# A Perceiver layer: the attention mask as a row of the stacked score operands, and the stack copies issued by the sync engine in one order with the weight loads

**Profile.** The page is one execution under the profiler, slowest core; times in us unless marked ns, Lnnn a source line. Parts: engine busy times, 40 slices in busy tenths (PEclk is TensorE's granted clock), DMA queues, the critical chain, the costliest instruction groups (busy, mean ns, idle before and its releaser), DMA issues.

```text
span 3543.3 us, 56011 instructions
## 1 busy us (share of the span) xinstructions
PE 3418.6 (96%) x19904; PEld 2936.0 (83%) x19904; DVE 2055.3 (58%) x3568; ACT 1706.7 (48%) x3681; POOL 1362.8 (38%) x1454
## 2 busy tenths in 40 slices
PE   7999999999999999989999999999999999999899
PEld 6888888888878778777878888888888787877777
DVE  5555566555562478874265555665555625788732
ACT  4444444444443477773344444444444435677632
POOL 5333344434342344353153434344343423444421
PEclk9999999999999999999999999999999999999999
DMA  3111111101112211012220101111111112011121
GB/s 112 43 43 37 39 42 32 52 27 51 30 40 63 69 28 40 22 34 84 74 78 27 53 27 45 35 37 48 33 48 33 42 54 78 19 40 25 43 60 39
DMA packets 65823, 161.59 MB, mean 46 GB/s; under 512 B 21456, under 2 KB 21456, under 8 KB 64656
## 3 DMA queue, kind: packets, MB, share of 16 engines
q1 hardware_dynamic: 59136, 135.77, 12.7%
q0 software_dynamic: 6544, 23.91, 2.7%
HBM read 138.68 MB, written 8.39 MB: 42 GB/s over the span
## 4 chain that ended last, share of the span: by engine, by line
PE 83%; DVE 10%; ACT 3%; POOL 3%; issue 2%; DMA 0%; ACTq 0%; SPq 0%; DVEq 0%; POOLq 0%
PE ring L1319 68%; PE ring L1339 6%; PE scores L1319 4%; PE ring L1590 3%; DVE arena L1243 3%; DVE nms L954 2%; DVE nm L952 2%; PE scores L1571 1%; PE scores L1573 1%; POOL hT_lo L473 1%; ACT probs L686 1%; POOL probs L489 1%; DVE res L948 1%; POOL arena L473 1%; DVE arena L919 1%
## 5 line engine op out<-in xcount | busy, mean ns | idle before, releaser
L1319 PE MATMUL ring<-w_hi,arena 128*128 128x512 f32 x2176 | 739.3, 399 | 29.0 <-POOL arena L615 13.6
L456 POOL TENSOR_TENSOR w_lo<-w_raw,w_hi 128x1024 fp32r<-128x1024 f32 (+1 forms) x224 | 507.6, 2269 | 357.9 <-ACT w_hi L664 357.9
L489 POOL TENSOR_SCALAR probs<-probs,rc 128x256 f32<-128x256 f32 (+1 forms) x768 | 411.0, 550 | 405.6 <-DVE rc L958 405.3
L473 POOL TENSOR_TENSOR arena<-tmp,arena 128x512 fp32r<-128x512 f32 x160 | 210.6, 1316 | 900.8 <-ACT arena L681 900.8
L686 ACT ACTIVATE probs<-scores,nms 128x257 f32<-128x257 f32 (+1 forms) x768 | 411.4, 541 | 257.4 <-DVE nms L954 252.2
L1319 PEld LDWEIGHTS ring<-w_hi,arena 128*128 128x128 f32 x2176 | 413.4, 190 | 119.5 <-issue 16.6
L1319 PE MATMUL ring<-hT_hi,w_hi 128*128 128x512 f32 (+1 forms) x1280 | 474.3, 371 | 7.2 <-POOL w_lo L456 3.7
L1319 PE MATMUL ring<-hT_lo,w_hi 128*128 128x512 f32 (+1 forms) x1280 | 471.5, 368 | 0.0
L1319 PE MATMUL ring<-hT_hi,w_lo 128*128 128x512 f32 (+1 forms) x1280 | 471.4, 368 | 0.0
L1319 PE MATMUL ring<-w_lo,arena 128*128 128x512 f32 x1088 | 430.8, 396 | 0.0
L948 DVE TENSOR_TENSOR res<-ring,res 128x512 f32<-128x512 f32 x416 | 285.1, 686 | 234.1 <-PE ring L1319 227.1
(11 more groups left out here) (95 smaller groups left out, 6545.0 us busy)
## 6 DMA issues: line engine op xcount, KB each, us to landing
w_raw<-wsets SPq DMA_DIRECT2D x208, 512.0 KB, 3.6
vr_raw<-vrows SPq DMA_DIRECT2D x52, 256.0 KB, 3.9
arena<-arena POOLq DMA_DIRECT2D x32, 256.0 KB, 3.1
res<-x SPq DMA_DIRECT2D x16, 256.0 KB, 3.9
latents<-res POOLq DMA_DIRECT2D x4, 1024.0 KB, 4.8
arena<-arena POOLq DMA_DIRECT2D x32, 128.0 KB, 2.2
res<-latents POOLq DMA_DIRECT2D x4, 1024.0 KB, 7.0
out<-res SPq DMA_DIRECT2D x16, 256.0 KB, 2.0
```

Source lines behind the costliest of these rows:

```text
L456: ins = g.tensor_tensor(W[1][:, lo:lo + width], w_raw[:, lo:lo + width], f32(W[0][:, lo:lo + width]), ALU.subtract)
L473: g.tensor_tensor(dst_lo, src, f32(dst_hi), ALU.subtract).then_inc(tmp_done, 1)
L489: ins = g.tensor_scalar(dst[:, q, :], dst[:, q, :], rc[:, j, q:q + 1], 1.0, ALU.mult, ALU.mult)
L1319: ins = t_.matmul(dst, lhs[a], rhs[b], start=(k == 0), stop=(k == n - 1))
```

**Old kernel.**

| | before |
|---|---|
| time, median of 3 runs | 3541.81 us (3541.14 to 3543.07) |
| the profiled execution's own time | 3545.18 us |
| its span | 3543.3 us |
| mean granted TensorE clock | 0.987 |
| TensorE matmul / weight load busy | 3418.6 us (96%) / 2936.0 us (83%) |
| VectorE busy | 2055.3 us (58%) |
| ScalarE busy | 1706.7 us (48%) |
| GpSimd busy | 1362.8 us (38%) |
| chain that ended last, by engine | TensorE 83%, VectorE 10%, ScalarE 3%, GpSimd 3%, issue 2% |
| layer-1 attention, score matmuls | from 1217 to about 1570 us, and from about 2990 to 3330 us |

**Reference program.**

```python
# layer 1; x is the context (256 tokens), latents come from layer 0 (256 tokens)
h = jnp.concatenate([x, latents], axis=1)
q = (latents @ q_w + q_b).reshape(b, k_len, NH, DH)             # NH = 16, DH = 32
kv = (h @ kv_w + kv_b).reshape(b, p + k_len, NH, DH, 2)
kmat, v = kv[..., 0], kv[..., 1]
attn = jnp.einsum('bkhd,bnhd->bhkn', q, kmat) / DH
full_mask = jnp.concatenate([attention_mask.astype(bool), jnp.ones((b, k_len), bool)], axis=-1)
attn = jnp.where(full_mask[:, None, None, :], attn, -jnp.inf)   # masks only the 256 context keys
attn = softmax(attn)
attn_out = jnp.einsum('bhkn,bnhd->bkhd', attn, v).reshape(b, k_len, H) @ out_w + out_b + latents
out = rmsnorm(attn_out, postnorm_w)
return gelu(out @ mlp_w1 + mlp_b1) @ mlp_w2 + mlp_b2 + latents
```

**Patch.** The mask becomes row 96 of the k stack, and row 96 of the q stack is ones, so the score matmul contracts over 97 rows and the matmul of one row is gone. GpSimd sets the ones and the zeros of these rows by memset, once in each half. VectorE makes the mask row in place, the sync engine copies it into `mask_row` once in each half, and for each four heads a third DMA copies the batch entry's 256 mask values into row 96 of the k stack. The three copies are issued by the sync engine, in the order of `L1_PLAN`, between the weight loads of that stretch, whose places are written out too. The stacks move within the arena: one tile of q and of k for each group of four heads instead of one for both.

```diff
-        lq, at = take([arena], 2 * LW, (2, 4, SEQ))
-        lk, at = take([arena], at, (2, 4, KEYS1))
-        lq, lk = lq[0], lk[0]
+        lv = arena[:, 2 * LW:2 * LW + 4 * VW].rearrange("p (t n) -> p t n", n=VW)
+        LQK, MLP_END = 2 * LW + 4 * VW, 2 * 4 * TOK
+        starts = [LQK + 4 * SEQ, LQK + 8 * SEQ, LQK, LQK + 8 * SEQ + 4 * KEYS1]
+        lq = [arena[:, a:a + 4 * SEQ].rearrange("p (f n) -> p f n", f=4) for a in starts[0::2]]
+        lk = [arena[:, a:a + 4 * KEYS1].rearrange("p (f n) -> p f n", f=4) for a in starts[1::2]]
         QH, QL, QH2 = KH, KH2, KL = [slice(i * DH1, (i + 1) * DH1) for i in range(3)]
-        STACK = slice(0, 3 * DH1)
-        maskrow = arena[MASK_AT:MASK_AT + 1, 2 * LW:2 * LW + HB * SEQ]
-
-        lv = arena[:, at:at + 4 * VW].rearrange("p (t n) -> p t n", n=VW)
+        STACK = slice(0, MASK_AT + 1)
+        INIT = 4
+        mask_raw = probs[MASK_AT:MASK_AT + 1, 0:HB * SEQ]
+        mask_row = arena[MASK_AT + 4:MASK_AT + 5, MLP_END:MLP_END + HB * SEQ]
...
@@ the sync engine @@
+            def load_sets(h, first, last):
+                with sp.Fori(first, last) as n:
+                    load_set(n + h * W_HALF, n)
+
+            def l1(s):
+                def load_next(g, k):
+                    load(g, s.n + k, SET_L1 + k)
+
+                sp.wait_ge(mask_done, s.h + 1)
+                alone(sp)
+                sp.dma_start(f32(mask_row), mask_raw).then_inc(mask_st, 16)
+                for kind, u, i in L1_PLAN:
+                    if kind == "k":
+                        b = u % HB
+                        sp.wait_ge(hi_done, s.job((kind, u, i)) + 1)
+                        sp.wait_ge(mask_st, 16 * (s.h + 1))
+                        alone(sp)
+                        sp.dma_start(f32(lq[i][QH2, :, :]), f32(lq[i][QH, :, :])).then_inc(stack_done, 16)
+                        sp.dma_start(f32(lk[i][KH2, :, :]), f32(lk[i][KH, :, :])).then_inc(stack_done, 16)
+                        sp.dma_start(f32(lk[i][MASK_AT:MASK_AT + 1, :, 0:SEQ]),
+                                     f32(mask_row[:, b * SEQ:(b + 1) * SEQ]).unsqueeze(1).broadcast_to([1, 4, SEQ])
+                                     ).then_inc(stack_done, 16)
+                    if kind == "c":
+                        k = 2 + u // HB
+                        if (u, i) == (0, 3):
+                            load_next(WO, 1)
+                        if u % HB == 3 and i == 0:
+                            load_next(WQ, k)
+                            load_pa(s.n + k, SET_L1 + k)
+                        if u % HB == 3 and i == 2:
+                            load_next(WK, k)
+                        if u % HB == 3 and i == 5:
+                            load_next(WV, k)
+                        if (u, i) == (HB, 7):
+                            load_next(WO, 2)
+
+            def load_half(h, last):
+                n, k = h * W_HALF + SET_L1 + 1, SET_L1 + 1
+                load_sets(h, 1, k)
+                load(WQ, n, k)
+                load(WK, n, k)
+                load_pa(n, k)
+                load(WV, n, k)
+                l1(only("l1", h))
+                load(WO, n + 2, k + 2)
+                load_sets(h, k + 3, last)
...
-            with sp.Fori(1, W_HALF - 1) as n:
-                load_set(n, n)
+            load_half(0, W_HALF - 1)
...
@@ GpSimd, first MLP and layer-1 attention @@
+                    pool.dma_start(mask_raw.bitcast(I32), mask[s.h]).then_inc(mask_ld, 16)
+                    pool.wait_ge(w_lo[WK], s.n + 2)
+                    g.memset(f32(arena[MASK_AT:MASK_AT + 1, MLP_END:LQK + 8 * SEQ]), 1.0).then_inc(init_done, 1)
+                    for i in range(2):
+                        g.memset(f32(lk[i][MASK_AT:MASK_AT + 1, :, SEQ:]), 0.0).then_inc(init_done, 1)
+                    pool.wait_ge(init_done, INIT * s.h + 3)
...
+                pool.wait_ge(ring_full, s.src.job(("G", 1, 3)) + 1)
+                alone(pool)
+                pool.wait_ge(w_lo[WV], s.n + 1)
+                g.memset(f32(arena[MASK_AT:MASK_AT + 1, LQK:MLP_END]), 1.0).then_inc(init_done, 1)
+                pool.wait_ge(init_done, INIT * (s.h + 1))
                 for kind, u, i in L1_PLAN:
...
-                    if kind == "k":
-                        pool.wait_ge(hi_done, s.job((kind, u, i)) + 1)
-                        alone(pool)
-                        pool.dma_start(f32(lq[QH2, i, :, :]), f32(lq[QH, i, :, :])).then_inc(stack_done, 16)
-                        pool.dma_start(f32(lk[KH2, i, :, :]), f32(lk[KH, i, :, :])).then_inc(stack_done, 16)
...
@@ VectorE @@
-            def mask_row(s):
+            def mask_bias(s):
                 dve.wait_ge(mask_ld, 16 * (s.h + 1))
-                v_.tensor_scalar(maskrow, probs[MASK_AT:MASK_AT + 1, 0:HB * SEQ].bitcast(I32), 0, MASKED,
-                                 ALU.is_equal, ALU.mult).then_inc(mask_done, 1)
+                v_.tensor_scalar(mask_raw, mask_raw.bitcast(I32), 0, MASKED, ALU.is_equal, ALU.mult).then_inc(mask_done, 1)
...
@@ TensorE @@
                         if i % 4 == 0:
                             pe.wait_ge(ring_free, s.job(("k", u, i // 4)) + 5)
-                            pe.wait_ge(stack_done, 32 * (s.h * 2 * UNITS + 2 * u + i // 4 + 1))
+                            pe.wait_ge(stack_done, 48 * (s.h * 2 * UNITS + 2 * u + i // 4 + 1))
                         if head == 0:
-                            pe.wait_ge(mask_done, s.h + 1)
+                            pe.wait_ge(init_done, INIT * (s.h + 1))
                         pe.wait_ge(exp_done, s.score(head) + 1)
                         for q in range(2):
-                            dst = S[head % 2][:, q, :]
-                            t_.matmul(dst, lq[STACK, i // 4, i % 4, q * P:(q + 1) * P], lk[STACK, i // 4, i % 4, :],
-                                      start=True, stop=False)
-                            ins = t_.matmul(dst[:, 0:SEQ], ones[MASK_AT:MASK_AT + 1, :], maskrow[:, b * SEQ:(b + 1) * SEQ],
-                                            start=False, stop=True)
+                            ins = t_.matmul(S[head % 2][:, q, :], lq[i // 4][STACK, i % 4, q * P:(q + 1) * P],
+                                            lk[i // 4][STACK, i % 4, :], start=True, stop=True)
                         ins.then_inc(s_full, 1)
```

More of the change, by code:

```diff
@@ L246, in build @@
         ident = sb("ident", [P, P])
-        ones = sb("ones", [P, P], F32R)
         prow = sb("prow", [P, D])
@@ L276, in build @@
         assert at <= AW
-        h1, _ = take(halves(AW), 0, (4, TOK))
+        h1, _ = take(halves(4 * TOK), 0, (4, TOK))
         lpt, at = take(halves(LW), 0, (2, 2, 512))
@@ L324, in build @@
         part_hi = sem("part_hi")
-        stack_done = sem("stack_done")
+        stack_done, init_done, mask_st = sem("stack_done"), sem("init_done"), sem("mask_st")
         row_done = sem("row_done")
@@ L414, in _ @@
                 load_x(1, p)
-            with sp.Fori(1, W_HALF) as n:
-                load_set(n + W_HALF, n)
+            load_half(1, W_HALF)
             end = only("mlp_end", 1)
@@ L433, in _ @@
             g.memset(half_neg[:, :], -0.5).then_inc(const_done, 1)
-            g.memset(f32(ones[:, :]), 1.0).then_inc(const_done, 1)
             g.memset(credit[:, 0:1], 0.0).then_inc(tmp_done, 2)
@@ L559, in mlp_in @@
                     alone(pool)
-                    pool.dma_start(probs[MASK_AT:MASK_AT + 1, 0:HB * SEQ].bitcast(I32), mask[s.h]).then_inc(mask_ld, 16)
+                    pool.dma_start(mask_raw.bitcast(I32), mask[s.h]).then_inc(mask_ld, 16)
[4 more added lines that the diff above has]
+                    pool.wait_ge(init_done, INIT * s.h + 3)
                 else:
@@ L856, in l1 @@
                         act.wait_ge(ring_full, s.job(e) + 1)
-                        dst, hi, width = (lq, QH, SEQ) if kind == "q" else (lk, KH, KEYS1)
+                        dst, hi, width = (lq[i], QH, SEQ) if kind == "q" else (lk[i], KH, KEYS1)
                         for f in range(4):
                             r, col = slice(f * DH1, (f + 1) * DH1), "qk".index(kind) * G1 + 4 * i + f
-                            ins = a_.activation(dst[hi, i, f, :], bank[r, 0:width], ACT.Identity, bias=pa[r, col:col + 1])
+                            ins = a_.activation(dst[hi, f, :], bank[r, 0:width], ACT.Identity, bias=pa[r, col:col + 1])
                             if f < 3:
@@ L891, in l1 @@
                         hi_of_tmp(s, None, e, hT[0][:, i, pair(0)], tmp[:, s.slot(e), :])
-            act.wait_ge(const_done, 3)
+            act.wait_ge(const_done, 2)
             a_.activation(credit[:, 2:3], ident[:, 0:1], ACT.Copy).then_inc(exp_done, 2)
@@ L1238, in l1 @@
                         parts = 3 * (s.h * len(L1_QK) + L1_QK.index(e))
-                        dst, lo, hi, width = (lq, QL, QH, SEQ) if kind == "q" else (lk, KL, KH, KEYS1)
+                        dst, lo, hi, width = (lq[i], QL, QH, SEQ) if kind == "q" else (lk[i], KL, KH, KEYS1)
```

(12 more changed lines are left out.)

**Predicted.** TensorE sets the pace and loses 7.3 us a unit, but VectorE's uneven load and the normalisation chain hold a unit at 41.3 us, from 45.80. Saving 4.5 us 16 times gives 72 us: 3470 us, between 3438 and 3506.

**Outcome.** New time over old: 0.9902, so faster.

| | before | after |
|---|---|---|
| time, median | 3541.47 us (3539.91 to 3543.07, 4 runs) | 3505.55 us (3502.49 to 3513.82, 4 runs) |
| ratio, 95% interval | | 0.9902 (0.9884 to 0.9921) |
| the profiled execution's span | 3543.3 us | 3512.0 us |
| TensorE matmul busy | 3418.6 us | 3311.8 us |
| VectorE / ScalarE / GpSimd busy | 2055.3 / 1706.7 / 1362.8 us | 2068.9 / 1707.4 / 1338.5 us |

A forecast was written before the change was run, and what follows sets the result against it.

The forecast's parts named there:

- the direction: Whole kernel: the change makes it faster, chance 0.95, against same 0.02 and slower 0.03.
- the first term: Second layer's attention: dropping the 1-row mask matmuls takes 0.9 us a head off TensorE, 7.3 us a unit.
- The mask matmuls leave 0.9 us a head on TensorE: Second layer's attention: 256 mask matmuls go, freeing 0.9 us of TensorE a head, 117 us in all.
- 117 us of pace: Second layer's attention: total TensorE time freed, from 7.3 us a unit; not all of it reaches the end.
- The copies and loads on the sync engine cost and give nothing: Stack copies leave GpSimd with some 7 us or more before their scores; later weight loads hide; no saving booked.
- What is given back: Each attention unit: 7.3 us leaves TensorE but only 4.5 us is saved, for a unit of 41.3 us.
- VectorE's load: Attention unit: at 38.5 us VectorE has 1.5 us slack; k evictions of some 3.0 us each make TensorE wait.
- the chain to the normalisation: One head, score through maximum, reciprocal and normalisation to transposes: about 3.9 us, longer than TensorE's 3.0 us for a bare head.
- The way to the other side: Stack copies queue or land late: all 32 groups of four heads wait 3 us each, about 3566 us; slower 0.03.

**Why the kernel became 1% faster, and not 2%.**

The prediction was right on the direction and on the first term, and wrong on the size: it gave 3470 us with a range of 3438 to 3506, a saving of 72 us, and the measured saving is 36 us. The measured 3505.55 us lies 0.45 us inside that range; with half of the saving missing that is no confirmation of the mechanism.

**The mask matmuls leave 0.9 us a head on TensorE: right.** From a head's first score matmul to its transposes it was 1.38 us with the two mask matmuls (1306.79 to 1308.17) and is 0.48 us without (1426.45 to 1426.93). TensorE's busy time fell by 106.8 us in the kernel, where 117 us of pace had been forecast. The two score matmuls start within 0.23 to 0.24 us of each other, as forecast. The Trainium skill, "TensorE: Matmul & The Clock Gate", "Back-to-back issue gap", gives about 216 ns for an isolated matmul of 512 columns at the full clock and about 131 ns for a sustained stream of weight loads and matmuls. The matmuls here are such a stream, and the trace, with 0.22 to 0.23 us from start to start, is close to the first figure and does not bear out the second.

**The copies and loads on the sync engine cost and give nothing: right as far as shown.** With the mask matmuls kept and the copies on the sync engine the kernel took 3541.40 us, a ratio of 0.9991 (0.9982 to 1.0001) to before. With the mask row and the copies back on GpSimd it took 3499.62 us. In neither kernel does a wait of TensorE in the attention end on a stack copy. The prediction let the move of the copies be worth nothing in either direction, and that is what the two runs show within their noise.

**What is given back: 2.8 us a unit was forecast, 5.3 us was measured. This step failed.** The prediction took a unit to be held by VectorE's load (37.0 us against the 38.5 us that TensorE would need) and by the chain to the normalisation, and put a unit at 41.3 us; it lasts 43.7. The chain, put at 3.9 us, does not hold a bare head (one with no further job): that took 3.27 us before and takes 2.76 after, with a wait of 0.23 us for the normalisation. In the changed kernel with the maximum taken over 288 of the 512 columns, VectorE's busy time fell by 56 us and the kernel took 3502.10 us, the same as the changed kernel within the noise. With the evictions of k cut to 64 of 512 columns instead, VectorE lost 64 us and the kernel took 3442.22 us. So it is not how much VectorE does, but where its work stands: between a k job and the next use of that job's PSUM bank. ScalarE's part of the same evictions was cut with VectorE's (by 50 us of its busy time); no run separates the two.

The main cause of the small gain is that latency: the bank of a k job is in use for 3.80 us after its eviction begins, and taking work from TensorE does not shorten that. Of the 5.3 us given back in a unit 3.0 are waits for the banks of k and q. With the evictions cut short in both kernels the mask row is worth 61 us, with whole evictions 36. The ring has four banks, so the fourth job behind a k job needs its bank. This is one k job of the changed kernel:

```profile
1436.26 0.63 PE L1619 MATMUL scores<-arena 97*128 97x512 f32 x2
...
1436.46 2.80 ACT L910 ACTIVATE arena<-ring,pa 32x512 fp32r<-32x512 f32 x4 [0.89 <-PE ring L1368]
1436.72 1.04 PE L1388 MATMUL ring<-ident,probs 128*128 128x128 f32 x8
1437.17 3.03 DVE L1292 SCALAR_TENSOR_TENSOR arena<-ring,pa,arena 32x512 fp32r<-32x512 f32 x4 [0.73 <-ACT arena L910]
1437.52 1.19 PE L1636 MATMUL ring<-arena 128*128 128x256 f32 x8
...
1440.26 0.39 PE L1368 MATMUL ring<-w_hi,cT_hi 128*128 128x256 f32 x1 [1.55 <-DVE arena L1292]
```

And this is the same place in the kernel before:

```profile
1317.77 2.79 ACT L860 ACTIVATE arena<-ring,pa 32x512 fp32r<-32x512 f32 x4 [1.32 <-PE ring L1319]
1318.48 3.03 DVE L1243 SCALAR_TENSOR_TENSOR arena<-ring,pa,arena 32x512 fp32r<-32x512 f32 x4 [1.15 <-ACT arena L860]
...
1321.57 0.39 PE L1319 MATMUL ring<-w_hi,cT_hi 128*128 128x256 f32 x1 [0.59 <-DVE arena L1243]
```

From the start of ScalarE's eviction to the job that needs the bank it is 3.80 us in both (1317.77 to 1321.57, 1436.46 to 1440.26). Between them TensorE has only the scores, two transpose jobs and a context product. The scores became 0.9 us shorter and the wait 0.96 us longer (0.59 to 1.55): at this place the change gained nothing.

The distances between the context jobs of one unit, in us, worked out from their starts in the two timelines (a unit from 1330.37 in before, from 1361.48 in after), show it for all eight heads. The jobs behind the context job are named; every head also has scores and transposes.

| interval with | k or q, and what follows | before | after | difference |
|---|---|---|---|---|
| 1 | (bare) | 3.27 | 2.76 | -0.51 |
| 2 | q | 4.66 | 3.71 | -0.95 |
| 3 | k | 6.11 | 5.75 | -0.36 |
| 4 | output job, waits for k's bank | 5.73 | 6.71 | +0.98 |
| 5 | output job | 4.66 | 3.76 | -0.90 |
| 6 | q | 4.67 | 3.71 | -0.96 |
| 7 | k | 6.11 | 5.69 | -0.42 |
| 8 | two v jobs, wait for k's bank; the next context waits for v | 10.59 | 11.61 | +1.02 |
| sum | | 45.80 | 43.70 | -2.10 |

Only three of the eight (2, 5 and 6) gained the full 0.9 us. Intervals 3 and 7 lose half of it because the k job now waits for the q job's bank, and interval 1 loses 0.4 us to a wait for the normalisation. Intervals 4 and 8 became longer. There the wait for k's bank grew by 1.0 us (0.68 to 1.66, 0.59 to 1.65) and gave back one head's saving, and a second wait gave back another:

```profile
1361.48 1.21 PE L1636 MATMUL ring<-arena 128*128 128x256 f32 x8 [1.45 <-POOL arena L518]
1363.39 1.09 PE L1388 MATMUL ring<-ident,probs 128*128 128x128 f32 x8 [0.23 <-POOL probs L534]
...
1369.50 0.36 PE L1368 MATMUL ring<-cT_hi,w_hi 128*128 128x256 f32 x1 [0.36 <-DVE arena L1292]
...
1376.56 0.47 PE L1368 MATMUL ring<-w_hi,arena 128*128 128x512 f32 x1 [1.66 <-DVE arena L1292]
...
1379.56 1.10 PE L1388 MATMUL ring<-ident,probs 128*128 128x128 f32 x8 [0.91 <-DVE gel L1317]
...
1389.34 0.39 PE L1368 MATMUL ring<-cT_hi,w_hi 128*128 128x256 f32 x1 [0.27 <-DVE arena L1292]
...
1396.41 0.36 PE L1368 MATMUL ring<-w_hi,cT_hi 128*128 128x256 f32 x1 [1.65 <-DVE arena L1292]
```

The context product waits 1.45 us for the low part of v, and the head after the output job waits 0.9 us for its normalisation. (The row at 1379.56 names another operation of VectorE that ended at almost the same time; the normalisation ended at 1379.51, and in the next unit the same row reads `[0.89 <-POOL probs L534]`.) In the kernel before the same places read:

```profile
1330.37 1.21 PE L1590 MATMUL ring<-arena 128*128 128x256 f32 x8 [0.49 <-POOL arena L473]
...
1346.29 0.47 PE L1319 MATMUL ring<-w_hi,arena 128*128 128x512 f32 x1 [0.68 <-DVE arena L1243]
...
1367.37 0.38 PE L1319 MATMUL ring<-w_hi,cT_hi 128*128 128x256 f32 x1 [0.59 <-DVE arena L1243]
```

The 5.3 us given back in a unit are then about 2.0 at k's bank, 1.0 at q's bank, 1.0 at the low part of v and 1.3 at the normalisation.

Three waits of 0.49, 0.68 and 0.59 us stood in each unit of before. Each says that its path has no slack, so that the 0.9 us taken off TensorE ahead of it must come back as wait. Read so, the trace of before gave 2.7 us of give-back a unit before any load was counted. That is half of it, and about the 2.8 us that the prediction reached by another way; most of the other 2.6 us came back at places where before listed no wait of the matmuls in that unit (q's bank twice, the normalisation twice). The prediction saw that TensorE waits in a head with a k eviction and booked it as VectorE's load.

How much of the shortfall is k's bank: with short evictions of k on both sides the mask row is worth 61 us (3503.40 to 3442.22), with full ones 36 us. So about 25 us (20 by the ratios) of the difference between 36 and the 107 us that left TensorE hang on the evictions of k. The beat of a unit says the same without the clock: the mask row takes 3.9 us off a unit with short evictions (43.86 to 39.96) and 2.1 with full ones. The rest is the other waits: those for the normalisation rose by 21.5 us (6.2 to 27.7) and those for the low part of v by 13.3 us (7.0 to 20.3), in the traces; no run took them away. When only the order was changed, with both output jobs behind the first k job, the waits for the banks fell from 51.4 to 31.5 us and those for the normalisation rose from 27.7 to 47.9, and the kernel took 3518.38 us: the two latencies share the same cover.

**Part of the 36 us is no shorter beat.** From the first to the last context product the two attention stages lost 34.3 us in all (347.97 to 327.78 us and 345.51 to 331.39). The first unit of each half gave 11.6 us of it, and the clock granted to TensorE there was higher after the change. The rows are the first unit of each half and the second of the first half, before and then after:

```profile
1233.12:1284.59 51.47, 48.38 (x283) 40.48 (x281) 36.53 (x65) 34.48 (x78) 28.39 (x34) 0.83 0.12 31
1284.59:1330.37 45.78, 43.91 (x292) 36.63 (x292) 37.01 (x68) 33.63 (x78) 16.98 (x24) 1.00 0.09 19
2993.28:3042.34 49.06, 45.82 (x282) 38.61 (x280) 36.33 (x65) 34.38 (x78) 28.37 (x34) 0.88 0.12 33
```

```profile
1230.01:1274.32 44.31, 36.28 (x267) 33.71 (x265) 36.73 (x65) 34.09 (x78) 26.34 (x30) 0.95 0.15 37
1274.32:1317.85 43.53, 37.23 (x276) 33.87 (x277) 37.52 (x68) 33.69 (x78) 14.93 (x20) 1.00 0.09 20
2976.73:3021.38 44.65, 36.80 (x266) 34.25 (x264) 36.64 (x65) 34.09 (x78) 26.36 (x30) 0.94 0.15 37
```

The beat explains 2.1 us of each; the other 7.4 us go with the clock (0.83 and 0.88, then 0.95 and 0.94). The prediction had no such term, and without it the saving would be nearer 29 us, an estimate (36 less 7.4). Why the clock stayed higher was not tested.

**The way to the other side, copies that land late or queue behind a weight load: it did not happen.** The prediction put this at about 3566 us. No wait of TensorE ends on these copies in the trace of the changed kernel.

**What to carry to other kernels.**

When work is taken from the busiest engine, walk the schedule place by place: wherever that engine already waits for something whose start does not move with the saving, the saving just ahead of it is worth nothing, however short the wait is. Here that reading finds 2.7 of the 5.3 us given back in a unit; for the rest, ask at each shared buffer and each handoff how much slack is left, not only where a wait is listed. The Trainium skill, "Perfetto Trace Analysis", "Identifying the Most-Contended Engine", says to optimise the most contended engine first, and to judge TensorE by its weight loads rather than by its matmuls; here TensorE was first by either (weight loads 83%, matmuls 96%, VectorE 58%), and two thirds of the busy time taken from it did not reach the end. After such a change the thing to shorten is the longest hold of a shared buffer (here the eight small evictions of a k bank: 63 us with seven eighths of their columns left out), and work that stands between the producer and the next user of that buffer must not be counted as free to remove.

**What the runs showed of the hardware.**

A wait of TensorE costs more than its row says. In the kernel before, the output job whose row has a wait of 0.68 us starts 1.88 us behind the start of its context product (1344.41 to 1346.29); with the evictions of k cut short the wait is gone and it is 1.03 us (1333.67 to 1334.70). That is 0.85 us. The v job whose row has 0.59 us starts 1.79 us behind (1365.58 to 1367.37), and 1.03 without the wait (1353.75 to 1354.78), 0.76 us. Each of these two waits cost 0.17 us more than its row: the overlap of a matmul with the one before it (those of 512 columns start 0.23 us apart and are shown 0.40 us long) is lost at a wait and stands in no row.

Two matmuls that contract over one row cost 0.9 us a head on TensorE, though the two score matmuls that remain, with more rows and twice the columns, take 0.48 us together. A row of mask values added to the contraction (96 to 97 rows) cost nothing that the starts show: the two matmuls over 97 rows start 0.24 us apart, and in the kernel before one over 96 rows starts 0.23 us behind a matmul over 128.
